# A fused SSM, expert and attention kernel: the attention of all batches is placed ahead of the first unit

### What is the reference?

```python
x = x + ssm(ctx, z=layernorm(x))     # conv, softplus(delta), scan over 256 steps with 16 states, D*u, silu gate
n = layernorm(x)
w = softmax(top2(n @ router + rb))   # 8 experts of 256x256, all of them computed
y = n + sum_e w_e * silu(n @ W_e + b_e) @ proj + pb
x = x + norm_w * y / sqrt(mean(y*y) + 1e-6)
q, k = ctx @ Wq.T + bq, ctx @ Wk.T + bk
x = x + layernorm(x) @ softmax(q @ k.T).T            # attention from ctx alone
n = layernorm(x)
alpha = softmax(relu(n @ W1 + b1) @ W2 + b2)         # 8 low-rank experts of rank 64
x = x + sum_k alpha_k * (n @ V_k.T) @ U_k.T
```

### What was edited?

The attention of all four batches stands ahead of unit 0 in the order. It works in the two PSUM banks of the experts, `hE[0]` and `hE[1]`, in place of `pP`: `q`, `k` and the transposes in the first, the energies in the second. The transposed attention `attT` has four buffers in place of three; to make room, `xout` lies in a free part of `ew_raw`. Waits follow: `q` no longer waits for the next batch's gate, `xc` no longer for an earlier attention, `attT` and `xm` wait for each other no more, and unit 0's first transpose waits for the last attention. All ranks are new: those that bear most on the order, and the core of the rest:

```diff
 "sp":
-  "x": ((0,),), "BC_rows": ((1, 6, 13, 17),),
-  "BC": ((2, 8, 14, 19), (4, 9, 15, 20), (5, 11, 16, 21), (7, 12, 18, 22)), "late": ((3,),), "eb_rows": ((10,),),
+  "x": ((0,),), "BC_rows": ((1, 8, 12, 18),), "late": ((2,),),
+  "BC": ((3, 9, 14, 19), (5, 10, 15, 20), (6, 11, 16, 21), (7, 13, 17, 23)), "eb_rows": ((4,),),
 "act":
-  "q": ((24, 58, 108, 145),), "aexp": ((30, 70, 120, 169),), "att": ((31, 73, 125, 182),), "attT": ((33, 75, 128, 186),),
-  dA of batch 0: 8, 10, 11, 13 ... 35    first "xn1": 41    last dA: 176 of 0 to 231
+  "q": ((9, 21, 31, 44),), "aexp": ((14, 24, 35, 48),), "att": ((16, 26, 38, 50),), "attT": ((18, 28, 40, 52),),
+  dA of batch 0: 8, 11, 15, 17 ... 43    first "xn1": 55    last dA: 179 of 0 to 231
 "dve":
-  "experts_hi": ((1,), (3,), (4,), (5,), (6,), (9,), (16,), (17,)),
-  "experts_lo": ((2,), (7,), (10,), (12,), (13,), (14,), (23,), (28,)),
-  "split_small": ((43,),), "amax": ((44, 105, 177, 256),), "arec": ((51, 111, 184, 260),),
-  scans of batch 0: 20 ... 58    "gated": ((62, 123, 197, 280),)    last g: 277 of 0 to 356
+  "experts_hi": ((1,), (2,), (4,), (5,), (9,), (11,), (39,), (42,)),
+  "experts_lo": ((3,), (7,), (8,), (12,), (14,), (15,), (59,), (60,)),
+  "split_small": ((17,),), "amax": ((23, 34, 47, 65),), "arec": ((26, 36, 50, 69),),
+  scans of batch 0: 19 ... 62    "gated": ((67, 124, 200, 281),)    last g: 279 of 0 to 356
 "pe":
-  "q": ((15, 44, 92, 119),), "en": ((17, 49, 95, 135),), "attT": ((23, 60, 112, 175),),
-  gT of batch 0: 6 ... 28    first "xn1T": 33    last gT: 169 of 0 to 231
+  "q": ((5, 13, 21, 30),), "en": ((7, 15, 24, 34),), "attT": ((11, 20, 28, 39),),
+  gT of batch 0: 8 ... 36    first "xn1T": 44    last gT: 171 of 0 to 231
...
+        xout = ew_raw[:, 2560:3072].rearrange("p (k d) -> p k d", k=2)
-        attT = sb("attT", [P, 3, H, L])
+        attT = sb("attT", [P, B, H, L])
-        xout = sb("xout", [P, 2, D])
...
-                    fn(qT[:, :], pP[:, 0:L], ACT.Identity, bias=cst["bq"]).then_inc(q_done.sem, 1)
-                    fn(kT[:, :], pP[:, L:2 * L], ACT.Identity, bias=cst["bk"]).then_inc(k_done.sem, 1)
+                    fn(qT[:, :], hE[0][:, 0:L], ACT.Identity, bias=cst["bq"]).then_inc(q_done.sem, 1)
+                    fn(kT[:, :], hE[0][:, L:2 * L], ACT.Identity, bias=cst["bk"]).then_inc(k_done.sem, 1)
...
                     wait(act, attT_mm, b)
-                    wait(act, xm_mm, H * (b - 3) + H - 1)
-                    fn(attT[:, b % 3], halves(pP[:, :]), ACT.Copy).then_inc(attT_done.sem, 1)
+                    fn(attT[:, b], halves(hE[0][:, :]), ACT.Copy).then_inc(attT_done.sem, 1)
...
                 if (b := at("xc")) is not None:
                     wait(pe, gate_done, b - 1)
-                    wait(pe, attT_done, b - 2)
...
                 if (b := at("q")) is not None:
                     if b == 0:
                         pe.wait_ge(late_in, 16)
-                    wait(pe, gate_done, min(b + 1, B - 1))
                     wait(pe, attT_done, b - 1)
...
                 if (b := at("en")) is not None:
                     wait(pe, q_done, b)
                     wait(pe, k_done, b)
+                    wait(pe, aexp_done, b - 1)
...
                 if (j := at("xn1T")) is not None:
                     wait(pe, xn1_done, j)
                     wait(pe, eg_done, j - 1)
+                    if j == 0:
+                        wait(pe, attT_done, B - 1)
...
                         if bank_a(j) is pP:
-                            wait(pe, attT_done, B - 1)
+                            wait(pe, gate_done, B - 1)
```

More of the change, by code:

```diff
@@ L63 @@
     "sp": {
-        "x": ((0,),), "BC_rows": ((1, 6, 13, 17),),
-        "BC": ((2, 8, 14, 19), (4, 9, 15, 20), (5, 11, 16, 21), (7, 12, 18, 22)), "late": ((3,),),
-        "eb_rows": ((10,),), "store": ((23, 24, 25, 26, 27, 28, 29, 30),),
+        "x": ((0,),), "BC_rows": ((1, 8, 12, 18),), "late": ((2,),),
+        "BC": ((3, 9, 14, 19), (5, 10, 15, 20), (6, 11, 16, 21), (7, 13, 17, 23)), "eb_rows": ((4,),),
+        "store": ((22, 24, 25, 26, 27, 28, 29, 30),),
     },
     "pool": {
-        "g_rstd": ((0, 1, 19, 27),), "du": ((2, 16, 45, 76),),
@@ L70 @@
-        "dBu": ((3, 21, 50, 81), (4, 22, 51, 83), (5, 23, 52, 87), (6, 26, 56, 89), (7, 28, 59, 90), (8, 29, 60, 94),
[4 rows of a table removed]
-        "esum": ((38, 57, 75, 92, 109, 122, 132, 140), (40, 58, 78, 95, 111, 124, 133, 141)),
-        "ynw": ((46, 64, 88, 105, 119, 129, 135, 144),), "yrms": ((47, 65, 91, 106, 118, 131, 137, 145),),
-        "a_rstd": ((54, 73, 98, 110, 125, 134, 139, 146),), "b_rstd": ((61, 85, 108, 117, 130, 138, 143, 147),),
+        "g_rstd": ((0, 1, 27, 70),), "du": ((2, 19, 47, 79),),
@@ L78 @@
+        "dBu": ((3, 20, 48, 82), (4, 21, 50, 86), (5, 22, 51, 87), (6, 24, 53, 90), (7, 25, 57, 91), (8, 28, 59, 95),
[4 rows of a table added]
+        "esum": ((37, 54, 75, 93, 109, 121, 131, 140), (38, 58, 76, 96, 111, 122, 132, 141)),
+        "ynw": ((44, 66, 84, 105, 118, 127, 137, 144),), "yrms": ((45, 67, 83, 104, 120, 126, 138, 145),),
+        "a_rstd": ((56, 72, 92, 110, 125, 135, 142, 146),), "b_rstd": ((63, 80, 102, 117, 133, 136, 143, 147),),
     },
     "act": {
-        "uth": ((0, 12, 37, 81),), "dtBC": ((1, 15, 43, 86),), "sp_abs": ((2, 17, 46, 91),),
@@ L81 @@
-        "sp_pos": ((3, 19, 48, 89),), "sp_exp": ((4, 23, 49, 98),), "zn": ((5, 9, 40, 79),),
-        "sp_log": ((6, 27, 66, 102),), "zth": ((7, 20, 50, 97),),
[3 rows of a table removed]
[L86 to L94, removed]
+        "uth": ((0, 13, 47, 85),), "dtBC": ((1, 20, 53, 94),), "sp_pos": ((2, 29, 61, 98),),
@@ new lines @@
+        "sp_abs": ((3, 25, 56, 99),), "sp_exp": ((4, 33, 77, 102),), "zn": ((5, 10, 60, 127),),
+        "sp_log": ((6, 42, 79, 105),), "zth": ((7, 36, 73, 151),),
[3 rows of a table added]
+        "q": ((9, 21, 31, 44),), "aexp": ((14, 24, 35, 48),), "att": ((16, 26, 38, 50),), "attT": ((18, 28, 40, 52),),
+        "xn1": ((55, 71, 95, 119, 145, 168, 187, 200),), "xh": ((57, 74, 100, 123, 147, 170, 189, 202),),
+        "gth": ((62, 84, 109, 130, 150, 172, 191, 206),),
+        "silu": ((64, 87, 112, 136, 154, 176, 193, 210), (66, 88, 116, 140, 160, 177, 194, 212), (68, 91, 118, 142,
+            163, 181, 195, 215), (70, 93, 121, 144, 166, 183, 197, 216)),
@@ L95 @@
+        "combT": ((76, 101, 125, 152, 175, 185, 204, 218),), "yss": ((80, 106, 131, 157, 178, 190, 205, 220),),
+        "xn2T": ((92, 113, 138, 161, 184, 198, 211, 223),), "xn3": ((107, 132, 156, 180, 199, 208, 221, 226),),
+        "xn3T": ((111, 134, 165, 186, 201, 209, 222, 227),), "h1": ((114, 139, 167, 188, 203, 213, 224, 229),),
+        "alpha": ((122, 148, 174, 192, 207, 217, 225, 230),), "avxT": ((128, 159, 182, 196, 214, 219, 228, 231),),
     },
     "dve": {
-        "u": ((0, 27, 66, 127),), "experts_hi": ((1,), (3,), (4,), (5,), (6,), (9,), (16,), (17,)),
@@ L98 @@
-        "experts_lo": ((2,), (7,), (10,), (12,), (13,), (14,), (23,), (28,)), "g_stats": ((8, 11, 19, 61),),
-        "delta": ((15, 47, 103, 155),), "gate": ((18, 37, 83, 151),),
-        "scan": ((20, 59, 121, 195), (22, 64, 125, 199), (24, 69, 131, 203), (29, 72, 133, 208), (31, 75, 142, 209),
[6 rows of a table removed]
-            120, 191, 277)), "split_small": ((43,),), "amax": ((44, 105, 177, 256),), "arec": ((51, 111, 184, 260),),
-        "gated": ((62, 123, 197, 280),), "m_stats": ((65, 70, 126, 136, 204, 224, 283, 285),),
@@ L109 @@
-        "m_mv": ((67, 85, 129, 140, 207, 228, 284, 287),), "xl": ((73, 100, 143, 182, 217, 263, 290, 311),),
-        "logit": ((76, 104, 148, 187, 221, 267, 291, 313),), "top": ((78, 106, 150, 189, 223, 268, 293, 315),),
-        "gap": ((80, 107, 153, 192, 226, 269, 294, 316),), "topf": ((82, 109, 159, 194, 229, 274, 298, 318),),
[3 rows of a table removed]
-        "a_stats": ((116, 160, 215, 247, 282, 306, 325, 341),), "a_mv": ((117, 163, 218, 249, 286, 309, 326, 342),),
-        "x3": ((135, 173, 227, 253, 292, 314, 335, 344),), "b_stats": ((137, 190, 233, 255, 295, 317, 336, 345),),
@@ L117 @@
-        "b_mv": ((141, 196, 240, 265, 296, 323, 338, 346),), "lg2": ((158, 211, 257, 297, 321, 330, 347, 351),),
-        "lmax": ((162, 222, 259, 299, 322, 332, 348, 352),), "avx": ((170, 232, 262, 303, 328, 333, 350, 353),),
-        "lrec": ((174, 230, 272, 302, 327, 337, 349, 355),), "xout": ((193, 250, 278, 308, 334, 343, 354, 356),),
+        "u": ((0, 27, 70, 132),), "experts_hi": ((1,), (2,), (4,), (5,), (9,), (11,), (39,), (42,)),
+        "experts_lo": ((3,), (7,), (8,), (12,), (14,), (15,), (59,), (60,)), "g_stats": ((6, 10, 18, 156),),
@@ new lines @@
+        "delta": ((13, 58, 113, 185),), "gate": ((16, 53, 107, 256),), "split_small": ((17,),),
+        "scan": ((19, 64, 123, 199), (21, 68, 125, 203), (22, 72, 133, 206), (28, 76, 135, 211), (30, 77, 141, 216),
[6 rows of a table added]
+            122, 196, 279)), "amax": ((23, 34, 47, 65),), "arec": ((26, 36, 50, 69),),
```

(33 more changed lines are left out.)

### Where does the old version spend its time?

The page is one execution under the profiler, slowest core; times in us unless marked ns, Lnnn a source line. Parts: engine busy times, 40 slices in busy tenths (PEclk is TensorE's granted clock), DMA queues, the critical chain, the costliest instruction groups (busy, mean ns, idle before and its releaser), DMA issues. The chain is left out here.

```text
span 258.7 us, 4024 instructions
## 1 busy us (share of the span) xinstructions
PE 223.5 (86%) x1132; PEld 170.6 (66%) x1132; DVE 203.4 (79%) x396; ACT 186.5 (72%) x438; POOL 168.7 (65%) x236
## 2 busy tenths in 40 slices
PE   8682967649679898999999989999999999989884
PEld 5451744438457676858767876887877869777562
DVE  2188879999999999999999999999996354445422
ACT  2239367875689999999999799599569485674340
POOL 3016825578598898899789799888767554380400
PEclk9955577777988999999999999999999999999999
DMA  7939819472049000049720000000000000000001
GB/s 258 403 124 367 340 38 291 168 206 121 0 111 345 39 1 3 1 104 340 312 64 0 21 3 1 0 4 20 1 0 23 0 0 24 0 3 20 23 0 41
DMA packets 7526, 24.70 MB, mean 95 GB/s; under 512 B 1224, under 2 KB 2896, under 8 KB 7120
## 3 DMA queue, kind: packets, MB, share of 16 engines
q1 hardware_dynamic: 7504, 24.44, 26.9%
HBM read 23.24 MB, written 1.18 MB: 94 GB/s over the span
## 5 line engine op out<-in xcount | busy, mean ns | idle before, releaser
L460 POOL TENSOR_TENSOR dBu<-du,Brep 128x512 f32<-128x512 f32 x64 | 82.4, 1296 | 19.1 <-DVE dA L806 18.9
L806 DVE TENSOR_TENSOR_SCAN dA<-dA,dBu 128x512 f32<-128x512 f32 x64 | 77.2, 1217 | 0.7 <-POOL dBu L460 0.2
L615 ACT ACTIVATE dA<-delta,negA_n 128x256 f32<-128x256 f32 x128 | 55.0, 466 | 10.6 <-DVE hC L819 10.2
L997 PE MATMUL yT<-early_sb,hC 128*128 128x128 f32 x256 | 40.7, 292 | 6.7 <-DVE hC L819 6.4
L819 DVE TENSOR_TENSOR hC<-dA,Crep 128x512 f32<-128x512 f32 x64 | 42.8, 678 | 3.2 <-PE yT L997 2.6
L997 PEld LDWEIGHTS yT<-early_sb,hC 128*128 128x128 f32 x256 | 31.0, 149 | 16.1 <-DVE hC L819 11.8
L629 ACT ACTIVATE ew_raw<-ew_raw,whalf 128x256 f32<-128x256 f32 x64 | 35.0, 594 | 4.5 <-POOL whalf L496 3.5
L746 DVE TENSOR_TENSOR ew_raw<-hE,ew_raw 128x512 f32<-128x512 f32 x32 | 21.6, 679 | 11.0 <-ACT ew_raw L629 10.9
L916 PE MATMUL hE<-ew_hi,xh 128*128 128x512 f32 x64 | 28.8, 450 | 1.0 <-DVE ew_raw L746 0.7
L916 PE MATMUL hE<-ew_lo,xh 128*128 128x512 f32 x64 | 25.5, 398 | 0.0
L916 PE MATMUL hE<-ew_hi,xl 128*128 128x512 f32 x64 | 25.4, 398 | 0.0
(11 more groups left out here) (179 smaller groups left out, 471.5 us busy)
## 6 DMA issues: line engine op xcount, KB each, us to landing
Brep<-BC_rows SPq DMA_DIRECT2D x16, 512.0 KB, 7.1
Crep<-BC_rows SPq DMA_DIRECT2D x16, 512.0 KB, 8.0
ew_raw<-experts SPq DMA_DIRECT2D x1, 2048.0 KB, 9.7
late_sb<-late SPq DMA_DIRECT2D x1, 1950.0 KB, 9.9
xin<-x SPq DMA_DIRECT2D x1, 1024.0 KB, 11.7
out<-xout SPq DMA_DIRECT2D x8, 128.0 KB, 1.9
early_sb<-early SPq DMA_DIRECT2D x1, 763.0 KB, 4.5
ctx<-ctxT SPq DMA_DIRECT2D x1, 512.0 KB, 6.0
```

Of the source, the lines that this page charges most:

```text
L460: nc.gpsimd.tensor_tensor(dBu[:, n % 2], du[:, b % 2], rows(Brep, b, n).unsqueeze(1).to_broadcast([P, H, L]), ALU.mult).then_inc(dBu_done. ...
L615: i = fn(halves(dA[n % 2][:, :])[:, h], delta[:, b % 2, h], ACT.Exp, scale=negA_n[:, h * DS + n:h * DS + n + 1])
L806: v.tensor_tensor_scan(out=dA[n % 2][:, :], data0=dA[n % 2][:, :], data1=dBu[:, n % 2].rearrange("p h l -> p (h l)"), initial=0.0, op0=ALU ...
L997: i = nc.tensor.matmul(halves(yT[:, :])[:, k, h * P:(h + 1) * P], hC[:, n % 2, h, k * P:(k + 1) * P], ident, is_transpose=True, start=Fals ...
```

### How long did it take before?

| | |
|---|---|
| median of 3 runs | 259.28 us (258.4 to 260.48) |
| the profiled execution's own time | 260.5 us |
| its span in the profile | 258.7 us |
| TensorE busy | 223.5 us, 86% |
| VectorE busy | 203.4 us, 79% |
| ScalarE busy | 186.5 us, 72% |
| GpSimd busy | 168.7 us, 65% |
| mean granted TensorE clock | 0.927 |

### Faster or slower?

New time over old: 1.0088, so slower.

The changed kernel takes 262.75 us (median of 15 runs, 260.38 to 265.59) and the kernel before 260.08 us (median of 15, 257.8 to 261.89). The ratio is 1.0088, with a 95% interval of 1.0052 to 1.0123: slower by 2.3 us. The ratio is taken from fast runs alone, without the slower state that four of the 15 runs of the changed kernel were in, and so it gives less than the 2.7 us between the medians. The profiled execution after took 261.47 us with a span of 259.7 us, only 1.0 us more than the span of before: the two profiled executions lie closer together than the medians do, so the size of the loss is read from the timed runs, and the traces tell where work and waits went.

The account below looks back on a forecast made before the run. VectorE was taken to set the pace where the change acts, TensorE to carry the end. Gains of -2.5 to -4 us plus 1 to 2 us for the later first scan gave near -2: 257.4 us, range 253.5 to 262 us.

Parts of the forecast that it names:

- Three of four attentions leave VectorE's full stretch: VectorE's steady stretch: three row maxima of 0.68 us and three reciprocals, about 2.5 us, leave it; its total work stays the same.
- the sign: Whole kernel: forecast faster, near -2 us; chances 0.42 faster by over 1%, 0.34 within 1%, 0.24 slower by over 1%.
- The tail loses the attention of batch 3 and some unit steps: End of the run: batch 3's attention leaves and a few unit steps move ahead of the last scan, gaining 1 to 2 us.
- 1 to 2 us of VectorE's early idle time are filled: From 20 to 40 us: of VectorE's 3.5 us idle, 1 to 2 us filled, helped by a busier, higher-clocked TensorE.
- The first scan starts 1 to 2 us later: First steps: constants load ahead of the first B and C rows, ScalarE and VectorE wait, scan 1 to 2 us later.
- At 0.64 of the clock the attention delays the transposes that VectorE waits for: Batch 0's scans: serial attention chain loses 0.3 us at each of 16 steps; 263 us; slower by over 1% had chance 0.24.

### Why was the prediction wrong?

The forecast was 257.4 us, faster by 0.7%; the kernel came out at 262.75 us, slower by 0.9% (1.0088, 1.0052 to 1.0123), just above the range of 253.5 to 262 us. The main cause of the measured outcome: moving the attention saved next to nothing, because three attentions in their old place cost the kernel only 0.3%, while the order that came with it prepares the late constants (router weights and expert biases) ahead of the first scan. That part alone, put into the kernel before, makes it slower by 0.6% (ratio 1.0058, 1.0032 to 1.0083), which is about 1.5 us of the 2.3.

In what follows, gating is VectorE's last piece of a batch's SSM part.

- **Three of four attentions leave VectorE's full stretch (three row maxima and three reciprocals, 2.5 us), and the sum counts 2.5 to 4 us of gain.** This step failed, and with it the sign. With the attention of batches 1 to 3 left out, the kernel before took 0.9971 of its time (0.9907 to 1.0034), 0.8 us less, and by the interval at most 2.4 us less. Its trace is tighter: from the end of batch 1's gating to the last output it has 149.2 us against 149.5, though 1.7 us of VectorE's pieces are gone. VectorE's busy time fell by 1.1 us in that stretch and its idle time grew by 0.8. The code of the change with the attention moved and the rest of the order as before has 149.2 us there too, and the change itself 149.3. The sum is also a little off in itself: the two gains that the forecast names, 1 to 2 us of idle time filled and 1 to 2 us in the tail, add up to 2 to 4 us.
- **The tail loses the attention of batch 3 and some unit steps, 1 to 2 us.** The tail did get shorter, from 61.8 to 59.2 us behind batch 3's gating, but the time wasn't saved. The attention was 0.2 us of it, as the kernel before without it has 61.6; the piece that the forecast took for its exp, 0.50 us at 196 us, is the scaling by the reciprocal behind it. The rest are unit steps that now stand ahead of the last scans, and the stretch from batch 1's gating to batch 3's, where VectorE is full, took 90.0 us in place of 87.7. The forecast counted what left the tail and not what it cost where it went.
- **1 to 2 us of VectorE's early idle time are filled, by a TensorE at a higher clock.** From 20 to 40 us the clock was 0.74 in place of 0.64, and VectorE 17.03 us busy in place of 16.51. That isn't shown to be the change's doing: the kernel before with the later attentions left out, whose instructions up to batch 0's gating are the same, had 0.75 and 17.81 us there. Over the whole kernel the clock did rise, from 0.921 to 0.941 in the runs of the kernel before to 0.935 to 0.960. But filled idle time isn't gained time. The change idles 3.0 us ahead of the first delta, where the kernel before idled 0.8. When six pieces of the experts' split were moved around it, out of the scans, the kernel went only from 1.0088 to 1.0072 of before, and batch 1 was gated at 107.42 us in place of 107.39, after new waits for ScalarE and TensorE.
- **The first scan starts 1 to 2 us later, because ScalarE and VectorE wait for the load of the constants.** It did start later, and more, at 29.23 us in place of 26.40, but not by that wait. The load landed in 7.5 us in place of 9.9, and no compute engine is seen waiting for it; only with the attention put early into the order of before did TensorE wait 1.9 us for it. What stood ahead of the scan was VectorE's own preparation of the constants, 26.19 to 28.3 us. Its 2.1 us of work weren't counted.
- **At 0.64 of the clock the attention delays the transposes that VectorE waits for, 263 us.** This was the way to the other side. Its number is close by luck, and its mechanism isn't what happened: from 32 to 52 us TensorE had its full clock and VectorE was 19.77 us of 20 busy. The chain can do it, though: with the attention put early into the order of before, at ranks that don't fit it, VectorE waited 1.0 to 1.8 us at each of its row maxima and 1.9 us at a reciprocal, and the kernel took 270.59 us.

What stays open is the remaining third of the loss (the intervals of the whole, 1.0052 to 1.0123, and of the part, 1.0032 to 1.0083, overlap), and how the part costs. From batch 1's gating on, the kernel before, the change and every kernel between them took 149.1 to 149.5 us, so the loss arises ahead of it. There two profiled executions of the same instructions differ by 1.5 us, and the kernel before with the early preparation gates batch 0 at 65.39 us in its trace, where the kernel before has 66.41. So the traces can't place a loss of 1.5 us. Moving the preparation back inside the new order brought the first scan to 27.18 us and made the kernel slower, 1.0158 of before: VectorE then waited 1.29 us for batch 0's energies and did the 2 us of preparation in a stretch without idle time. So the price of the late start was measured in the old order, and the loss of the new one isn't a single piece that can be undone. The rest of the rank tables was not taken apart.

### What carries over to other kernels?

When several engines are all nearly full, don't take the work that leaves the fullest one for the gain; leave the work out for one run and see what it costs before moving it anywhere. Work that leaves the tail arrives somewhere else, and has to be priced there too. An operation moved ahead of the first step of a long serial loop delays that step by its full length, even if it doesn't wait for its data. Where a fixed order ties four engines together, a rank is right only beside its neighbours: attention pieces at much the same places between the scans made VectorE wait at no row maximum in one order and at all four in another, which was 4% slower. And compare traces by stretches between the same two pieces: here such a stretch late in the kernel repeated within 0.4 us over all the kernels, while the start differed by 1.5 us with the same instructions.

### What did the runs show of the hardware?

TensorE's clock differed by kernel in the first 100 us, and was higher where more matmuls stood: from 44 to 60 us 0.50 with 35 matmuls in 8.99 us, 0.82 with 54 in 10.91 us. So the 19 more matmuls added 1.9 us to TensorE's busy time, 0.10 us each, where the 54 take 0.20 us each; with three of them left out there the kernel was 0.15% faster, which isn't clear of zero. The clock also differed between two executions of the same instructions: 0.64 and 0.75 from 20 to 40 us.

VectorE was 3.1 us longer busy after (206.5 us against 203.4) with the same 396 instructions. Two groups of operations that read two SBUF tensors have 3.2 us more than before, and others a little less. The groups (busy us, mean ns), of the kernel before and of the kernel after:

```profile
L789 DVE TENSOR_TENSOR ew_lo<-ew_raw,ew_hi 128x512 fp32r<-128x512 f32 x8 | 5.3, 679 | 0.0
L769 DVE SCALAR_TENSOR_TENSOR u<-uth,uhalf 128x512 f32<-128x512 f32 x4 | 2.7, 682 | 5.9 <-ACT uhalf L549 5.9
```

```profile
L788 DVE TENSOR_TENSOR ew_lo<-ew_raw,ew_hi 128x512 fp32r<-128x512 f32 x8 | 7.3, 949 | 0.0
L768 DVE SCALAR_TENSOR_TENSOR u<-uth,uhalf 128x512 f32<-128x512 f32 x4 | 3.9, 977 | 5.1 <-ACT uhalf L549 4.9 <-PE yT L915 0.2
```

One case, the GpSimd side and then the VectorE side of the kernel after:

```profile
69.52 1.27 POOL L460 TENSOR_TENSOR dBu<-du,Brep 128x512 f32<-128x512 f32 x1
...
69.56 1.77 DVE L768 SCALAR_TENSOR_TENSOR u<-uth,uhalf 128x512 f32<-128x512 f32 x1 [0.21 <-PE yT L915]
```

u starts 0.04 us after GpSimd's dBu and ends 0.54 us after dBu's end, somewhat less than its length in the kernel before (0.68 us). The Trainium skill, "SBUF — State Buffer", section "SBUF: two separate sides", says that a GpSimd operation and a VectorE operation with two SBUF inputs lock a shared port pair for a whole instruction, and the loser fully blocks; this row agrees. What these waits do to the total was not tried by itself.
